# Routing weights of blocks 1 to 3: spread over the partitions by DMA into SBUF instead of by TensorE products into PSUM

## The chip, the cores and the metric

The kernel runs on one core of a Trainium2 chip. The metric is the device time of one execution in microseconds (us). Before the change it is 316.9 us, the median of three runs (316.78 to 317.34). Five engines work side by side and meet only at semaphores: TensorE (PE, with its weight loads as PEld), VectorE (DVE), ScalarE (ACT), GpSimd (POOL) and SyncE (SP), which here only issues DMAs.

## The reference

One layer over 2048 tokens of width 512: an embedding, a gated linear recurrence over the sequence, and a mixture of eight small experts of which each token uses two. All of it is float32. The part that matters here is the last:

```python
scores = jax.nn.softmax(jnp.einsum('bsh,he->bse', x, G), axis=-1)
value, indices = jax.lax.top_k(scores, TOPK)                 # TOPK = 2 of E = 8
onehot = jax.nn.one_hot(indices, E, dtype=value.dtype)
w = jnp.einsum('bsk,bske->bse', value, onehot)
gate = jax.nn.silu(jnp.einsum('bsh,efh->bsef', x, gate_w))
up = jnp.einsum('bsh,efh->bsef', x, up_w)                    # F = 64 features per expert
out = jnp.einsum('bsef,bse,ehf->bsh', gate * up, w, down_w)
lr = jnp.einsum('bsh,erh->bser', x, lora_A)                  # R = 16
out = out + LORA_SCALE * jnp.einsum('bser,bse,ehr->bsh', lr, w, lora_B)
```

## The kernel before

The tokens are cut into four blocks (0 to 3) of 512. A product of two float32 tensors is made of three TensorE products of rounded parts (high times high, high times low, low times high; lines 263 to 265 in `split_product`), each 128x128 weights by 512 columns.

For a block, `experts(b)` handles the 8 x 64 = 512 expert features in four chunks c = 0 to 3 of 128 features (two experts each) and the LoRA features in a fifth, `LORA`. The order is `ORDER = (0, 1, 2, LORA, 3)`. The features lie on the partitions and the 512 tokens along the row. For each chunk TensorE makes the gate and the up product (12 matmuls each) in PSUM banks `ring0` to `ring3`, ScalarE takes a tanh of the gate (`silu`), VectorE multiplies gate (`silu_gate`, line 1079), up (`silu_up`, line 1086) and the routing weight (`weigh`, line 1096) into `prod`, ScalarE rounds the product to its high part (`high_prod`, line 722) and VectorE makes the low part (`low_prod`, line 1102). Then `down` multiplies by the down weights, one product of 15 matmuls for each of four groups of 128 tokens j = 0 to 3, into banks `rows`. For j = 0 and 1 (`first_downs`), the first four chunks of both go first, and the fifth, chunk 3, of both after that; each chunk waits for its low part.

The routing weights start as a table of 128 tokens by 8 experts. VectorE makes it in 21 small steps (`route_steps`), and its last two write the high and the low part side by side into `route_w`. `turn_weights` transposes it on TensorE (line 393), ScalarE copies the result from PSUM into `weights_T` (`copy_weights`, line 744), and `spread(bank, c)` multiplies it by a 0/1 selector (line 370), so that each of 128 partitions of a PSUM bank gets the row of its own expert: the multiplier that `weigh(b, c)` needs. There are five such products for a block, 20 in all. The factor 0.5 of the silu sits in the selector.

The order on every engine is written out by hand. In block b's expert stage VectorE also runs the recurrence (`recur`, lines 1001 and 1006) of block b + 1, between the steps of the chunks. VectorE works in order, so whatever stands behind a waiting `weigh` waits too. SyncE issues the weight loads, and then the stores of finished rows (line 257), in order. In blocks 1 and 2 `turn_weights` stands behind the first gate product, and in blocks 0 and 3 behind the second.

Of the kernel before, what the change touches and what calls it, by code (L numbers as in the profile page):

```python
# [12 lines left out]
P = 128  # L13
# [3 lines left out]
BT = 512  # L17
# [23 lines left out]

EARLY = (1, 2)
BANK_GATE, BANK_UP = ((0, 3, 3, 2), (0, 3, 2, 3)), ((1, 2, 2, 0), (1, 0, 3, 0))
BANK_SPREAD, BANK_LORA = ((0, 1, 0, 1, 3), (2, 1, 0, 1, 2)), 1
# [4 lines left out]
def tower_program(nc, ids, tok_emb, codebook, proj, w_in, a_param, router, w_ffn,  # L49
                  identity, selector, rank, out):  # L50
    ctx = ExitStack()
    with ctx:
# [48 lines left out]
        route_w = sb("route_w", [P, TT, P], F32R)  # L101

        logits_T = prod[:, 2, :]
        weights_T = xg_hi[:, 3, :]
        proj_raw = chan[:, 0, :]
# [27 lines left out]
        spread_done = sem("spread_done")  # L133
        lora_done = sem("lora_done")
# [77 lines left out]

        def back_bank(b, t):
# [18 lines left out]
        def _(sp):  # L232
# [28 lines left out]
        def _(pe):  # L261
# [54 lines left out]
            def turn_back(b, t):  # L316
                if t == 0:
                    pe.wait_ge(scanned, KC * (b + 1))
                    if b == 0:
# [70 lines left out]
            def turn_weights(b):  # L390
                pe.wait_ge(routed, ROUTE * (b + 1))
                for j in range(TT):
                    mm = pe.transpose(turn[0][:, j * P:(j + 1) * P],
                                      route_w[:, j, :].bitcast(F32), ident[:, :])
                mm.then_inc(weights_turned, 1)

            def experts(b):
                early = b in EARLY
                gates_of, ups_of = BANK_GATE[early], BANK_UP[early]

                def gate_part(c):
                    if b == 0:
                        pe.wait_ge(ffn_lo_ready, c + 1)
                    expert(b, c, 0, gates_of[c])

                def up_part(c):
                    expert(b, c, 1, ups_of[c])

                def spread_to(c):
                    spread(BANK_SPREAD[early][c], c)  # L410

                def gates_read(m):

                    if b < NB - 1:
                        pe.wait_ge(tanh_done, 2 * KC * (b + 1) + m + 5)

                gates_read(0)
                gate_part(0)
                gates_read(1)
                if early:  # L420
                    turn_weights(b)
                    up_part(0)
                    gates_read(2)
                    pe.wait_ge(weights_T_ready, b + 1)
                    spread_to(0)
                    gates_read(3)
                    gate_part(1)
                    pe.wait_ge(gate_used, KC * b + 1)
                    up_part(1)
                    pe.wait_ge(up_used, KC * b + 1)  # L430
                    spread_to(1)
                    pe.wait_ge(weighted, GC * b + 1)
                    gate_part(2)
                    pe.wait_ge(gate_used, KC * b + 2)
                    up_part(2)
                    pe.wait_ge(up_used, KC * b + 2)
                    spread_to(2)
                else:
                    up_part(0)
                    gates_read(3)  # L440
                    gate_part(1)
                    turn_weights(b)
                    gates_read(2)
                    up_part(1)
                    pe.wait_ge(weights_T_ready, b + 1)
                    pe.wait_ge(gate_used, KC * b + 1)
                    spread_to(0)
                    pe.wait_ge(up_used, KC * b + 1)
                    spread_to(1)
                    pe.wait_ge(gate_used, KC * b + 2)  # L450
                    gate_part(2)
                    pe.wait_ge(up_used, KC * b + 2)
                    up_part(2)
                    pe.wait_ge(weighted, GC * b + 1)
                    spread_to(2)
                pe.wait_ge(weighted, GC * b + 2)
                if b == 0:
                    pe.wait_ge(ffn_lo_ready, KC + 1)
                for k in range(KC):
                    la = slice(LA + k * P, LA + (k + 1) * P)  # L460
                    mm = split_product(ring[BANK_LORA][:, :], ffn_hi[:, la], ffn_lo[:, la],
                                       x2_hi[:, k, :], x2_lo[:, k, :], k == 0, k == KC - 1)
                mm.then_inc(lora_done, 1)
                pe.wait_ge(gate_used, KC * b + 3)
                spread_to(LORA)
                pe.wait_ge(up_used, KC * b + 3)
                gate_part(3)
# [3 lines left out]
                pe.wait_ge(weighted, GC * b + 3)  # L471
                up_part(3)
                pe.wait_ge(lora_copied, b + 1)
                spread_to(3)
# [130 lines left out]
            experts(0)  # L605
# [14 lines left out]
            gate(2, 5)  # L620
            project(3, 0)
            turn_logits(1)
            gate(2, 6)
            project(3, 2)
            gate(2, 7)
            experts(1)
# [15 lines left out]
            gate(3, 7)  # L642
            experts(2)
# [6 lines left out]
        def _(act):  # L650
# [9 lines left out]
            def full_1(b, j):  # L660

                if j == 0 and b > 1:
                    act.wait_ge(gated, KC * b)

# [869 lines left out]
```

## Time and profile before

| | |
|---|---|
| median of 3 runs | 316.9 us |
| the profiled execution's own time | 317.46 us |
| its span, first to last instruction | 315.7 us |
| PE busy | 300.3 us, 95% |
| DVE / ACT / POOL busy | 70% / 44% / 21% |
| mean granted TensorE clock | 0.995 of full speed |

Busy time says how long an engine had an instruction in flight, not that this work set the end. That is read from the chain of waits and from the timeline. Consecutive matmuls overlap in the records: a matmul's record lasts about 0.39 us, and the next begins 0.227 us after it began. So the time that a matmul costs is read from the distance of the starts. Stretches are given in us from the start of the span.

### The profile page before, as it was taken

What the parts mean: (1) busy time and instruction counts of PE and PEld (TensorE: products, weight loads), DVE (VectorE), ACT (ScalarE), POOL (GpSimd) and SP (SyncE); (2) the same over time, 40 slices, a digit from 0 to 9 for tenths busy, and PEclk for the clock granted to TensorE, in tenths of its full rate; (3) what the DMA queues carried; (4) which work ended last, traced back from release to release, by engine and by line L of the source; (5) the groups of instructions that cost most, each with busy time, mean ns of one, the idle gap of its engine ahead of it and who ended that gap; (6) DMA issues with size and microseconds to landing.
All of it is one profiled execution on the core that took longest, in us unless ns stands there. A gap on an engine that the chain in (4) does not pass through costs nothing.

```text
span 315.7 us, 4012 instructions
## 1 busy us (share of the span) xinstructions
PE 300.3 (95%) x1494; PEld 250.5 (79%) x1494; DVE 219.6 (70%) x448; ACT 137.5 (44%) x220; POOL 66.0 (21%) x70
## 2 busy tenths in 40 slices
PE   4679999989999999999999999999999999999996
PEld 3569988768887788888888888888888888888874
DVE  4786889969879858661999838641769887346521
ACT  4365799947644313344393303234592302113200
POOL 6878075287020000370020000100000011000000
PEclk9979999999999999999999999999999999999999
DMA  6434710051000002020000001100000002000011
GB/s 187 127 100 138 257 68 6 0 147 44 1 2 1 0 0 102 33 86 2 0 1 2 1 0 66 69 0 0 2 0 0 2 1 100 2 33 0 0 64 71
DMA packets 6739, 13.54 MB, mean 43 GB/s; under 512 B 1754, under 2 KB 2089, under 8 KB 6720
## 3 DMA queue, kind: packets, MB, share of 16 engines
q1 hardware_dynamic: 4496, 10.05, 9.4%
q0 software_dynamic: 1792, 2.91, 3.4%
q10 hardware_dynamic: 432, 0.33, 0.3%
q8 instruction: 12, 0.20, 0.3%
q14 instruction: 7, 0.06, 0.1%
HBM read 10.90 MB, written 4.19 MB: 48 GB/s over the span
## 4 chain that ended last, share of the span: by engine, by line
PE 77%; POOL 7%; issue 7%; DVE 5%; DMA 1%; ACT 1%; POOLq 0%; DVEq 0%
PE ring L263 16%; PE ring L265 16%; PE ring L264 16%; PE rows L263 6%; PE rows L265 6%; PE rows L264 6%; PE turn L298 4%; POOL hidden L1407 2%; PE turn L378 2%; POOL latents L1407 2%; PE ring L370 1%; PE ring L327 1%; PE rows L292 1%; PE rows L291 1%; DMA latents<-codebook,image_idx 1%
## 5 line engine op out<-in xcount | busy, mean ns | idle before, releaser
L263 PE MATMUL ring<-x_hi,ffn_hi 128*128 128x512 f32 x144 | 57.0, 396 | 0.5 <-DVE prod L1096 0.2
L265 PE MATMUL ring<-x_hi,ffn_lo 128*128 128x512 f32 x144 | 56.3, 391 | 0.0
L264 PE MATMUL ring<-x_lo,ffn_hi 128*128 128x512 f32 x144 | 56.1, 390 | 0.0
L1430 POOL TENSOR_SCALAR rstd<-moments 128x4 f32<-128x4 f32 (+1 forms) x10 | 4.9, 491 | 174.6 <-DVE moments L934 174.5
L263 PE MATMUL ring<-xg_hi,win_hi 128*128 128x512 f32 (+1 forms) x108 | 41.0, 380 | 0.1
L264 PE MATMUL ring<-xg_lo,win_hi 128*128 128x512 f32 (+1 forms) x108 | 39.6, 367 | 0.0
L265 PE MATMUL ring<-xg_hi,win_lo 128*128 128x512 f32 (+1 forms) x108 | 39.6, 367 | 0.0
L722 ACT ACTIVATE xg_hi<-prod 128x512 fp32r<-128x512 f32 x20 | 12.6, 630 | 48.2 <-DVE prod L1096 48.2
L263 PEld LDWEIGHTS ring<-x_hi,ffn_hi 128*128 128x128 f32 x144 | 27.1, 188 | 6.7 <-DVE prod L1096 0.7
L263 PE MATMUL rows<-ffn_hi,xg_hi 128*128 128x512 f32 x80 | 31.9, 399 | 0.1
L265 PEld LDWEIGHTS ring<-x_hi,ffn_lo 128*128 128x128 f32 x144 | 27.0, 188 | 5.8
L264 PEld LDWEIGHTS ring<-x_lo,ffn_hi 128*128 128x128 f32 x144 | 27.1, 188 | 5.5
L265 PE MATMUL rows<-ffn_hi,xg_lo 128*128 128x512 f32 x80 | 31.2, 390 | 0.0
L264 PE MATMUL rows<-ffn_lo,xg_hi 128*128 128x512 f32 x80 | 31.2, 390 | 0.0
L1108 DVE TENSOR_TENSOR hidden<-hidden,rows 128x512 f32<-128x512 f32 x16 | 11.0, 687 | 18.8 <-PE rows L265 18.8
L950 DVE TENSOR_SCALAR normed<-hidden,moments,rstd 128x512 f32<-128x512 f32 x32 | 18.4, 606 | 8.2 <-POOL rstd L1433 8.2
L263 PEld LDWEIGHTS ring<-xg_hi,win_hi 128*128 128x128 f32 x108 | 20.4, 188 | 3.7 <-DVE xg_lo L957 0.7
L265 PEld LDWEIGHTS ring<-xg_hi,win_lo 128*128 128x128 f32 x108 | 20.3, 188 | 3.5
L264 PEld LDWEIGHTS ring<-xg_lo,win_hi 128*128 128x128 f32 x108 | 20.4, 189 | 2.9
L1407 POOL DMA_INDIRECT latents<-codebook,image_idx x16 | 20.9, 1307 | 5.5 <-issue 4.2
L1006 DVE TENSOR_TENSOR_SCAN chan<-decay,carry,chan 128x512 f32<-128x512 f32 x16 | 20.6, 1285 | 0.6
L931 DVE BATCH_NORM_STATS2 stats<-hidden 128x6 f32<-128x512 f32 x32 | 20.5, 681 | 0.0
(160 smaller groups left out, 579.0 us busy)
## 6 DMA issues: line engine op xcount, KB each, us to landing
out<-hidden SPq DMA_DIRECT2D x16, 256.0 KB, 2.0
decay<-w_in SPq DMA_DIRECT2D x2, 512.0 KB, 5.0
x_full<-w_in SPq DMA_DIRECT2D x2, 512.0 KB, 3.9
x_full<-w_ffn SPq DMA_DIRECT2D x2, 512.0 KB, 3.8
hidden<-w_ffn SPq DMA_DIRECT2D x2, 512.0 KB, 4.5
prod<-w_ffn SPq DMA_DIRECT2D x2, 512.0 KB, 4.6
prod<-w_ffn SPq DMA_DIRECT2D x2, 256.0 KB, 4.3
chan<-proj ACTq DMA_DIRECT2D x1, 256.0 KB
```

What stands on the lines that cost most here:

```text
L263: pe.matmul(acc, w_hi, x_hi, start=first, stop=False)
L264: pe.matmul(acc, w_hi, x_lo, start=False, stop=False)
L265: return pe.matmul(acc, w_lo, x_hi, start=False, stop=last)
L298: mm = pe.transpose(bank[:, c * P:(c + 1) * P], normed[:, j % 2, c * P:(c + 1) * P], ident[:, :])
L378: mm = pe.matmul(turn[0][:, :], router_w[:, k * 2 * E:k * 2 * E + P], x[:, k, :], start=(x is x2_hi and k == 0), stop=(x is x2_lo and k == ...
L722: act.activation(xg_hi[:, c, :], prod[:, c % 3, :], ACT.Copy)\
L931: dve.bn_stats(stats[:, t, :], row(b, t)).then_inc(done, 1)
L950: dve.tensor_scalar(normed[:, j % 2, :], row(b, j), moments[:, j, 0:1], rstd[:, j, :], ALU.subtract, ALU.mult)\
L1006: dve.tensor_tensor_scan(chan[:, c, :], decay[:, c, :], chan[:, c, :], initial=carry[:, c, :], op0=ALU.mult, op1=ALU.add)\
L1108: dve.tensor_tensor(row(b, j), row(b, j), rows[j % 2][:, :], ALU.add)\
L1407: pool.indirect_dma_start(out=dst(j), out_offset=None, in_=table, in_offset=bass.IndirectOffsetOnAxis(ap=idx[:, t:t + 1], axis=0), bounds_ ...
L1430: pool.tensor_scalar(rstd[:, first:last, :], moments[:, first:last, 1:2], EPS, None, ALU.add).then_inc(done, 1)
```

## The change

In blocks 1 to 3 the five selector products go. ScalarE copies the 16 useful rows of the transposed table (rows 0 to 7 the weight times 0.5, rows 8 to 15 the weight) from PSUM into 16 partitions of `latents` (`weights_raw`), and SyncE issues five DMAs per block from there, each of which writes 128 partitions x 512 floats, 256 KB: chunk c reads two partitions 64 times each, and LORA reads eight partitions 16 times each. The destinations are `x_full` (chunks 0 to 3) and half of `normed` (LORA). `weigh` waits for the DMA of its chunk and multiplies by the SBUF tile. Block 0 is as before. With the PSUM banks freed, gate and up products of blocks 1 to 3 take other banks and wait less for one another. The routing chain of blocks 1 and 2 is moved forward: `turn_logits(1)` stands ahead of a projection, the exp ahead of two others on ScalarE, the route steps ahead of other VectorE work, and `turn_weights` and `copy_weights` ahead of the first gate product.

```diff
         @block.sync
+            def spread(b, c):
+                if c == 0:
+                    sp.wait_ge(weights_T_ready, b + 1)
+                    if b < NB - 1:
+                        sp.wait_ge(gated, KC * (b + 2))
+                if c == LORA:
+                    sp.wait_ge(x2_turned, TT * (b + 1))
+                    src = weights_raw[E:2 * E, :].unsqueeze(1).to_broadcast([E, R, BT])
+                else:
+                    src = weights_raw[2 * c:2 * c + 2, :].unsqueeze(1).to_broadcast([2, F, BT])
+                sp.dma_start(spread_to(c), src).then_inc(spread_in[c], 16)
+
             for b in range(NB):
+                if b:
+                    for c in ORDER:
+                        spread(b, c)
                 for t in range(TT):
                     sp.wait_ge(finished, TT * b + t + 1)
                     sp.dma_start(out[TT * b + t], row(b, t)).then_inc(stored, 16)
...
         @block.tensor
+            def experts(b):
+                gates_read(b, 0)
+                gate_part(b, 0)
+                gates_read(b, 1)
+                up_part(b, 0)
+                if b == NB - 1:
+                    turn_weights(b)
+                gates_read(b, 2)
+                gate_part(b, 1)
+                gates_read(b, 3)
+                up_part(b, 1)
+                pe.wait_ge(gate_used, KC * b + 1)
+                gate_part(b, 2)
+                pe.wait_ge(up_used, KC * b + 1)
+                up_part(b, 2)
+                pe.wait_ge(gate_used, KC * b + 2)
+                lora(b)
+                pe.wait_ge(up_used, KC * b + 2)
+                gate_part(b, 3)
...
         @block.scalar
             def copy_weights(b):
...
+                    act.wait_ge(latents_split, 2 * (NB + 1))
+                    act.wait_ge(weighted, GC * b)
+                    act.activation(weights_raw, turn[0][0:2 * E, :], ACT.Copy)\
+                        .then_inc(weights_T_ready, 1)
...
         @block.vector
             def weigh(b, c):
...
-                dve.wait_ge(spread_done, GC * b + AT[c] + 1)
-                dve.tensor_tensor(slot, slot, ring[BANK_SPREAD[b in EARLY][c]][:, :],
-                                  ALU.mult)\
-                    .then_inc(weighted, 1)
+                if b == 0:
+                    dve.wait_ge(spread_done, AT[c] + 1)
+                    spread = ring[BANK_SPREAD[c]][:, :]
+                else:
+                    dve.wait_ge(spread_in[c], 16 * b)
+                    spread = spread_to(c)
+                dve.tensor_tensor(slot, slot, spread, ALU.mult).then_inc(weighted, 1)
```

How the instructions stand now is shown at two places. First TensorE in block 1, from the transpose of the routing weights to the first down product. Before (L370 is the selector product, `ring` and `rows` are PSUM banks; lines left out are matmuls of the gate, up and LoRA products):

```order
L393 MATMUL turn0<-ident,route_w 128x128 [waits routed,tanh_done]
...
L370 MATMUL ring2<-xg_hi,select 128x512 [waits weights_T_ready,tanh_done]
L263 MATMUL ring3<-x2_hi,ffn_hi 128x512 [waits tanh_done]
...
L370 MATMUL ring1<-xg_hi,select 128x512 [waits up_used]
L263 MATMUL ring2<-x2_hi,ffn_hi 128x512 [waits weighted]
...
L370 MATMUL ring1<-xg_hi,select 128x512 [waits lora_copied]
L263 MATMUL rows0<-ffn_hi,xg_hi 128x512 [waits prod_lo_ready,embedded]
```

And now, the first row of each product (L418 is the transpose, L286 the first matmul of a product):

```order
L418 MATMUL turn0<-ident,route_w 128x128 [waits routed]
...
L286 MATMUL ring0<-x2_hi,ffn_hi 128x512 [waits gate_used]
...
L286 MATMUL ring1<-x2_hi,ffn_hi 128x512 [waits up_used]
...
L286 MATMUL ring2<-x2_hi,ffn_hi 128x512 [waits gate_used]
...
L286 MATMUL rows0<-ffn_hi,xg_hi 128x512 [waits prod_lo_ready,embedded]
```

No selector product is left, and the transpose stands ahead of the first gate product. No gate or up product waits for `weighted` (a finished `weigh`) any more; what still does so, through the low parts, is the down product.

Second SyncE, from the last weight loads to the stores of block 1. Before:

```order
L253 DMA prod<-w_ffn 128x1024 [waits select_ready]
L253 DMA prod<-w_ffn 128x512
L253 DMA prod<-w_ffn 128x1024 [waits ffn_lo_ready]
L253 DMA prod<-w_ffn 128x512 [waits ffn_lo_ready]
L257 DMA out<-hidden 128x512 [waits finished] x16
```

And now:

```order
L280 DMA out<-hidden 128x512 [waits finished] x4
L272 DMA x_full<-latents 128x1x512 [waits gated,weights_T_ready]
L272 DMA x_full<-latents 128x1x512 x2
L272 DMA normed<-latents 128x1x512 [waits x2_turned]
L272 DMA x_full<-latents 128x1x512
L280 DMA out<-hidden 128x512 [waits finished] x4
```

Five DMAs stand between the stores of block 0 and those of block 1, and the same five ahead of the stores of blocks 2 and 3. The one of chunk 3 is the last of its five.

## Rows read from the trace of the kernel before

**Rows 1.** The page: busy time by engine, and the chain of waits.
```profile
PE 300.3 (95%) x1494; PEld 250.5 (79%) x1494; DVE 219.6 (70%) x448; ACT 137.5 (44%) x220; POOL 66.0 (21%) x70
...
PE 77%; POOL 7%; issue 7%; DVE 5%; DMA 1%; ACT 1%; POOLq 0%; DVEq 0%
```

**Rows 2.** Windows, from block 1's gates to the end; columns stand above.
```profile
core 0: us, PE busy (x) PEld busy (x) DVE busy (x) ACT busy (x) POOL busy (x), PEclk, DMA share, GB/s
127.00:316.00 189.00, 185.40 (x898) 154.00 (x896) 116.85 (x237) 65.57 (x107) 14.32 (x17) 1.00 0.06 22
```

**Rows 3.** Timeline of PE at a selector product: start, duration, instruction.
```profile
168.03 0.40 PE L265 MATMUL ring<-x_hi,ffn_lo 128*128 128x512 f32 x1
168.26 0.40 PE L370 MATMUL ring<-xg_hi,select 128*128 128x512 f32 x1
168.49 0.39 PE L263 MATMUL ring<-x_hi,ffn_hi 128*128 128x512 f32 x1
```

**Rows 4.** Timeline of block 1: last tanh of the gates, then DVE.
```profile
156.90 0.60 ACT L694 ACTIVATE decay<-ring 128x512 f32<-128x512 f32 x1 [3.03 <-PE ring L265]
...
157.18 0.19 DVE L1072 TENSOR_TENSOR route_w<-route,route_w 128x32 fp32r<-128x32 f32 x1
163.57 0.69 DVE L1096 TENSOR_TENSOR prod<-prod,ring 128x512 f32<-128x512 f32 x1
...
183.57 0.69 DVE L1096 TENSOR_TENSOR prod<-prod,ring 128x512 f32<-128x512 f32 x1
184.96 0.69 DVE L1102 TENSOR_TENSOR xg_lo<-prod,xg_hi 128x512 fp32r<-128x512 f32 x1 [0.70 <-ACT xg_hi L722]
```

**Rows 5.** Timeline of PE where chunk 3 enters the down product, blocks 1, 2, 3.
```profile
188.25 0.39 PE L263 MATMUL rows<-ffn_hi,xg_hi 128*128 128x512 f32 x1
...
259.78 0.39 PE L263 MATMUL rows<-ffn_hi,xg_hi 128*128 128x512 f32 x1
...
303.78 0.39 PE L263 MATMUL rows<-ffn_hi,xg_hi 128*128 128x512 f32 x1
```

**Rows 6.** Timeline of block 2: last tanh; weigh and what follows; down.
```profile
226.63 0.60 ACT L694 ACTIVATE decay<-ring 128x512 f32<-128x512 f32 x1 [2.12 <-PE ring L265]
...
254.21 0.69 DVE L1096 TENSOR_TENSOR prod<-prod,ring 128x512 f32<-128x512 f32 x1
...
256.23 0.66 DVE L1102 TENSOR_TENSOR xg_lo<-prod,xg_hi 128x512 fp32r<-128x512 f32 x1
...
261.94 0.48 PE L263 MATMUL rows<-ffn_hi,xg_hi 128*128 128x512 f32 x1
```

**Rows 7.** Timeline of block 3: copy of the weights; first and last weigh.
```profile
280.97 0.59 ACT L744 ACTIVATE xg_hi<-turn 128x512 fp32r<-128x512 f32 x1
...
284.37 0.68 DVE L1096 TENSOR_TENSOR prod<-prod,ring 128x512 f32<-128x512 f32 x1
...
299.10 0.69 DVE L1096 TENSOR_TENSOR prod<-prod,ring 128x512 f32<-128x512 f32 x1
```

**Rows 8.** DMA issues on the page: count, KB each, us from issue to landing.
```profile
out<-hidden SPq DMA_DIRECT2D x16, 256.0 KB, 2.0
```

**Rows 9.** Windows with all 16 DMA engines busy (columns as rows 2).
```profile
38.00:40.00 2.00, 2.00 (x11) 1.65 (x10) 2.00 (x4) 1.91 (x3) 0.00 (x0) 1.00 1.02 419
191.00:192.00 1.00, 1.00 (x11) 1.00 (x10) 1.00 (x2) 0.67 (x2) 0.00 (x0) 1.00 1.02 381
```

**Rows 10.** Windows where the granted clock fell (columns as rows 2).
```profile
16.00:18.00 2.00, 0.44 (x2) 0.20 (x2) 1.34 (x4) 0.38 (x1) 1.67 (x4) 1.00 0.33 99
18.00:20.00 2.00, 1.71 (x10) 1.57 (x11) 1.68 (x4) 1.01 (x2) 1.70 (x2) 0.79 0.52 119
20.00:22.00 2.00, 2.00 (x8) 1.60 (x8) 2.00 (x4) 2.00 (x5) 1.55 (x2) 0.50 0.41 155
22.00:24.00 2.00, 2.00 (x17) 2.00 (x16) 2.00 (x6) 1.98 (x4) 1.40 (x2) 0.86 0.05 9
```

More of the change, by code:

```diff
@@ L133, in tower_program @@
         spread_done = sem("spread_done")
+        spread_in = [sem(f"spread_in{c}") for c in range(GC)]
         lora_done = sem("lora_done")
@@ L211, in turn_1_bank, with spread_to @@
             return rows[j - 2] if b < 2 and j >= 2 else turn[j % 2]
+        def spread_to(c):
+            return normed[:, 1, :] if c == LORA else x_full[:, c, :]
         def back_bank(b, t):
@@ L393, in turn_weights @@
                     mm = pe.transpose(turn[0][:, j * P:(j + 1) * P],
-                                      route_w[:, j, :].bitcast(F32), ident[:, :])
+                                      route_w[:, j, :], ident[:, :])
                 mm.then_inc(weights_turned, 1)
[L397 to L456, printed above, removed]
@@ L457, in experts, with lora @@
+            def lora(b):
                 if b == 0:
@@ L467, in experts, with gate_part, up_part, gates_read @@
-                gate_part(3)
+            def gate_part(b, c):
+                if b == 0:
+                    pe.wait_ge(ffn_lo_ready, c + 1)
+                expert(b, c, 0, BANK_GATE[b > 0][c])
+            def up_part(b, c):
+                expert(b, c, 1, BANK_UP[b > 0][c])
+            def gates_read(b, m):
+                if b < NB - 1:
+                    pe.wait_ge(tanh_done, 2 * KC * (b + 1) + m + 5)
+            def experts_0():
+                gates_read(0, 0)
+                gate_part(0, 0)
+                gates_read(0, 1)
+                up_part(0, 0)
+                gates_read(0, 3)
+                gate_part(0, 1)
+                turn_weights(0)
+                gates_read(0, 2)
+                up_part(0, 1)
+                pe.wait_ge(weights_T_ready, 1)
+                pe.wait_ge(gate_used, 1)
+                spread(BANK_SPREAD[0], 0)
+                pe.wait_ge(up_used, 1)
+                spread(BANK_SPREAD[1], 1)
+                pe.wait_ge(gate_used, 2)
+                gate_part(0, 2)
+                pe.wait_ge(up_used, 2)
+                up_part(0, 2)
+                pe.wait_ge(weighted, 1)
+                spread(BANK_SPREAD[2], 2)
+                pe.wait_ge(weighted, 2)
+                lora(0)
+                pe.wait_ge(gate_used, 3)
+                spread(BANK_SPREAD[LORA], LORA)
+                pe.wait_ge(up_used, 3)
+                gate_part(0, 3)
+                pe.wait_ge(weighted, 3)
+                up_part(0, 3)
+                pe.wait_ge(lora_copied, 1)
+                spread(BANK_SPREAD[3], 3)
@@ L663, in full_1 @@
                     act.wait_ge(gated, KC * b)
+                if j == 0 and b > 2:
+                    act.wait_ge(weighted, GC * (b - 1))
                 act.wait_ge(x1_lo_ready, TT * b + j + 1)
@@ L765, in experts @@
                 act.wait_ge(prod_lo_ready, GC * b + 2)
-                act.activation(prod[:, LORA % 3, :], ring[BANK_LORA][:, :], ACT.Copy)\
+                act.activation(prod[:, LORA % 3, :], ring[BANK_LORA[b > 0]][:, :], ACT.Copy)\
                     .then_inc(lora_copied, 1)
```

74 lines of the change are left out of this document (42 added, 32 removed).

## Prediction

> **What bounds the kernel now.** I read the page first: PE is busy for 95% of the span, and 77% of the chain that ended last is PE [rows 1]. Busy time alone proves little, so I asked for the windows: from 127 us to the end PE is busy 185.4 of 189 us at full clock [rows 2]. The timeline says the same: in blocks 1 to 3 each matmul starts about 0.227 us after the one before, and nowhere after 127 us is there a hole that a wait explains. TensorE bounds the part that the change touches. An instruction taken off it is worth its full time, as long as nothing new makes it wait. So two questions remain: what fifteen products cost, and whether fifteen DMAs arrive as early as the products did.
>
> **What is removed.** A selector product costs the distance between the starts around it: 168.26 to 168.49, 0.23 us [rows 3]. Fifteen go (five in each of blocks 1 to 3): 15 x 0.23 = 3.45 us. The transposes of the table stay. The 512 columns of the copy on ACT stay, and `weigh` reads SBUF instead of PSUM at the same width (0 assumed, at most 0.1 us each way, 15 times, and DVE is busy only 117 of the 189 us [rows 2]). The moved steps I count at nothing: they are the same instructions in another order, and turning the weights ahead of the first gate product costs PE nothing if the table is ready. In block 1 it was ready at 157.4 [rows 4] with 1.2 us of additions and 0.7 us of gating ahead of or between the steps; now one of those stands behind, the logits turn 0.9 us earlier, and I get 155.7 against some 156.6, just ahead of the last tanh [rows 4], at which PE arrives. If that cover is gone, it costs the difference, under 1 us.
>
> **When the DMAs can start.** SP waits for the copy of the weights and, in blocks 1 and 2, for the last `gate_x`. Block 1: the last tanh ends at 157.5 [rows 4], the copy takes 0.6 [rows 7], the last `gate_x` ends near 158.15; start 158.2. Block 2 in the same way: tanh ends at 227.2 [rows 6], start 227.8. Block 3: the copy stays behind the tanh of chunk 1, and ends at 281.6 [rows 7].
>
> **What one DMA costs.** Trace before has no copy from SBUF to SBUF and none that repeats its source, so I bound it. The nearest by size is the store, 256 KB from 128 partitions: 2.0 us from issue to landing [rows 8]. Of that 0.7 us is moving (381 GB/s [rows 9]), 1.3 us fixed. This is the lower end, 2.0 us. But the store reads 128 partitions, and rows 9 show all 16 DMA engines at work (share 1.02). The new DMAs read 2 partitions, by a pattern of 2 x 64 repeats. If the work is divided along that outer count, two engines do it, one per partition. An engine moved 419/16 = 26.2 GB/s [rows 9], so two need 262 KB / 52.4 = 5.0 us. If both, reading neighbouring partitions, also get no more than the path of one engine, it is 262/26.2 = 10.0 us; at the 381 GB/s of the store 11.0 us. The five DMAs of a block go through the same queue: four chunks on the same two engines add up, and LORA (8 partitions, 32.8 KB per engine) adds 1.25 us ahead of chunk 3. Chunk 3 thus lands 2 to 4 us, 1.3 + 20 + 1.25 = 22.6 us, or 1.3 + 40 + 1.25 = 42.6 us after the start.
>
> I take the last. The rows nearest to it are those of one engine: in rows 9 each engine reads or writes 8 partitions of its own at 24 to 26 GB/s, and no row shows two engines getting more out of a place of SBUF than one gets.
>
> [...]
>
> **What then waits.** In blocks 1 and 2 chunk 3 must pass weigh, high part, low part before its down product.
> - Block 1: lands 158.2 + 42.6 = 200.8. From weigh to low part 183.57 to 185.65 [rows 4], 2.1 us. PE takes chunk 3 at 202.9 instead of 188.25 [rows 5]: +14.6.
> - Block 2: 227.8 + 42.6 = 270.4; here two statistics stand between, 254.21 to 256.89 [rows 6], 2.7 us; 273.1 against 259.78 [rows 5]: +13.3. Behind it DVE still has two additions, two normalisations, statistics and a `finish` before PE may start the third token group: 4.3 us instead of the 261.94 - 259.78 = 2.2 us of before [rows 5, 6]: +2.1. Together +15.4.
> - Block 3: 281.6 + 42.6 = 324.2, + 2.1 = 326.3 against 303.78 [rows 5]: +22.5. Nothing lies beside it.
>
> The 3.45 us saved is inside these waits and is not taken off again. Sum: 52.5 us. PE is idle for 10 to 20 us in each block. Early in the kernel, after a stretch with PE busy 0.44 of 2 us, the granted clock fell to 0.5 (1.2 GHz) and came back: 0.79, 0.50, 0.86 over three windows of 2 us [rows 10], which is 1.7 us of work lost. Three times: 5 us. 317.5 + 52.5 + 5 = 375.0 for the profiled execution, which lay 0.6 above the median of the runs: **374 us**.
>
> **Rivals.**
> 1. *Two engines, each at its own rate* (5.0 to 5.5 us a chunk). Chunk 0 lands in block 1 at 164.5 instead of the 163.57 that weigh needs [rows 4]; the later chunks gain on their need, and chunk 3 lands at 181, ahead of the end of its up product. Blocks 1 and 2 keep their 2.3 us. Block 3 has no such time: 281.6 + 22.6 + 2.1 = 306.3 against 303.78, +2.5; at 5.5 us a chunk +4.6. Net +0.2 to +2.3: 317 to 319 us. For it: rows 9 give no sign of a shared path. Against: neighbouring partitions.
> 2. *Faster: all 16 engines work on each DMA*, at 2.0 us like the store [rows 8]. Then all five land within 5 us; chunk 0 of block 3 at 283.6, before its weigh at 284.37 [rows 7]. The 3.45 us are gained whole: 313.5 us. For it: all large DMAs of before are spread so. Against: none of them has an outer count of 2. It decides for faster as soon as a chunk takes under about 4.8 us.
> 3. *Something between*, for example a shared path at half again one engine's rate, 6.7 us a chunk. Blocks 1 and 2 lose a us or two, and block 3 9 us: about 328 us.
>
> **How the numbers follow.** 0.55 for the forecast, 0.20 for rival 1, 0.19 for rival 2, 0.06 for rival 3. The forecast's own range is 364 (9.2 us a chunk) to 386 (11.0 us a chunk). To hold 8 in 10 the whole range reaches from 316.8, which takes in most of rival 1, to 384. Within 0.2%, 0.6 us, is what this measurement can't tell from no change. Faster gets rival 2 and a little of rival 1, 0.20; same gets the low part of rival 1, 0.07; slower the rest, 0.73.
>
> **What would show it.** Steps right: 15 fewer L370 products; in the expert stages of blocks 1 to 3 a DMA share near 2/16 = 0.12 for 40 us with about 26 GB/s; DVE's `weigh` waiting for the DMA in `x_full`; chunks landing 10 us apart; PE idle 10 us or more ahead of chunk 3's down product, with a lower granted clock behind it. A share near 1 for under 1 us per DMA would show rival 2, and 0.12 with 50 GB/s rival 1. The forecast is wrong if weigh does not wait.

## The result: 377.4 us instead of 317.1 us

The changed kernel takes 377.38 us, the median of four runs (376.68 to 377.83), against 317.12 us for the kernel before in the same session (four runs, 316.78 to 317.68). The ratio is 1.1907 [1.1885, 1.1928]. The forecast was 374.0 us. Its mechanism is the one that the runs show, but two of its terms were mis-sized, in opposite directions, and TensorE waits at other places than it named; this is taken apart below.

### The profile after

The page of the changed kernel: busy time by engine; granted TensorE clock in 40 slices; the chain of waits; the new DMA's issues.

```profile
PE 312.7 (83%) x1479; PEld 255.8 (68%) x1479; DVE 218.9 (58%) x448; ACT 136.7 (36%) x220; POOL 64.5 (17%) x70
...
PEclk9699999999999999999887999999858999966779
...
PE 40%; DMA 25%; SPq 14%; DVE 8%; issue 6%; POOL 5%; ACT 2%; ACTq 0%; POOLq 0%; DVEq 0%
...
x_full<-latents SPq DMA_DIRECT2D x12, 256.0 KB
```

Against [rows 1] PE has fifteen instructions fewer (1479 for 1494), and its share of the chain falls from 77% to 40%. DMA (1% before) and the DMA issues of SyncE (SPq, absent before) hold 39% together. PE's busy time is not smaller but 12.4 us larger. That is no added work: where the granted clock is lower, the same matmul lasts longer (0.63 us in the record at a clock of 0.51, in block 3 behind chunk 3, for 0.39 us at 1.00), and the clock row dips in slices 20 to 22, 29 to 31 and 36 to 39, once in each block from 1 to 3.

The windows of the same kernel, from block 1's gates to the end, and then the stretches of the three blocks in which the DMAs run. Columns as in rows 2: length, busy time of each engine with its instructions, granted clock, DMA share, GB/s.

```profile
127.00:374.80 247.80, 197.50 (x874) 159.44 (x872) 115.78 (x237) 64.66 (x107) 14.33 (x17) 0.90 0.13 33
156.00:203.00 47.00, 35.56 (x132) 27.16 (x130) 24.16 (x40) 14.32 (x22) 1.72 (x2) 0.89 0.14 29
242.00:290.00 48.00, 34.93 (x148) 28.38 (x147) 23.71 (x39) 14.71 (x22) 0.00 (x1) 0.86 0.14 28
314.00:361.00 47.00, 26.71 (x95) 20.46 (x93) 10.26 (x16) 5.37 (x10) 0.00 (x0) 0.78 0.14 28
```

From 127 us to the end it was 189 us with 3.6 us of PE idle [rows 2]; now it is 247.8 us with 50.3 us idle. The three stretches hold 11.4, 13.1 and 20.3 us of that. And in all three 0.14 of the DMA engines' time is busy, about 2 of 16, at 28 to 29 GB/s. With all sixteen at work the rows of before had 381 to 419 GB/s [rows 9]. The packets say the same. A store of before is 128 packets of 2 KB and 16 under 512 B (two stores from 190 to 193 us: 288 packets, 32 of them under 512 B), so one small packet for each of its 16 engines, if that is how they are to be counted. The stream of block 1 (156.7 to 202 us) has 640 of 2 KB and 16 under 512 B in its queue: 4 x 2 + 8, as it would be with two engines for a chunk and eight for LORA. The forecast had put this as a condition; here it is measured.

What waited, in the view of waits: engine, tile and line, releaser, us in all, times, longest.

```profile
DVE prod L1144 <- DMA x_full<-latents: 71.2, 12, 9.9
...
PE ring L286 <- DVE prod L1122: 21.7, 4, 13.6
...
PE rows L286 <- DVE xg_lo L1148: 13.6, 6, 4.2
...
PE turn L352 <- DVE chan L1042: 11.2, 2, 10.6
```

The first row is the cause. L1144 is `weigh`, and each of its twelve chunks waits for its DMA. The other three are how PE comes to feel it: not in one wait but in three kinds. VectorE works in order, and while it sits at a `weigh`, nothing behind it runs. So `silu_up` (L1122) does not free the PSUM banks for the next products, the low part (L1148) does not come for the down product, and the recurrence (L1042) does not give the tiles that PE transposes.

The timeline of VectorE, `weigh` alone: start, duration, instruction, in brackets the idle time before it. Block 1, the last chunk of block 2, then block 3.

```profile
169.13 0.69 DVE L1144 TENSOR_TENSOR prod<-prod,x_full 128x512 f32<-128x512 f32 x1 [6.88 <-DMA x_full<-latents]
179.95 0.69 DVE L1144 TENSOR_TENSOR prod<-prod,x_full 128x512 f32<-128x512 f32 x1 [4.41 <-DMA x_full<-latents]
190.50 0.69 DVE L1144 TENSOR_TENSOR prod<-prod,x_full 128x512 f32<-128x512 f32 x1 [6.03 <-DMA x_full<-latents]
193.82 0.69 DVE L1144 TENSOR_TENSOR prod<-prod,normed 128x512 f32<-128x512 f32 x1
201.43 0.69 DVE L1144 TENSOR_TENSOR prod<-prod,x_full 128x512 f32<-128x512 f32 x1 [3.42 <-DMA x_full<-latents]
...
287.81 0.69 DVE L1144 TENSOR_TENSOR prod<-prod,x_full 128x512 f32<-128x512 f32 x1 [2.15 <-DMA x_full<-latents]
...
327.12 0.69 DVE L1144 TENSOR_TENSOR prod<-prod,x_full 128x512 f32<-128x512 f32 x1 [9.93 <-DMA x_full<-latents]
338.09 0.69 DVE L1144 TENSOR_TENSOR prod<-prod,x_full 128x512 f32<-128x512 f32 x1 [8.89 <-DMA x_full<-latents]
348.16 0.69 DVE L1144 TENSOR_TENSOR prod<-prod,x_full 128x512 f32<-128x512 f32 x1 [6.67 <-DMA x_full<-latents]
...
359.43 0.69 DVE L1144 TENSOR_TENSOR prod<-prod,x_full 128x512 f32<-128x512 f32 x1 [5.88 <-DMA x_full<-latents]
```

Where the brackets name the DMA, the wait ended with the landing, so the start is the landing time. Only LORA (`normed`) had no wait. The landings stand 10.1 to 11.3 us apart. The first `weigh` of block 1 stood at 163.57, the last at 183.57 [rows 4]; now they are at 169.13 and 201.43. So what is late is not so much the first DMA as the rate.

The issues of SyncE in the same kernel (start, how long the issues held SP; x3 is three issues in a row). The first row of each block gives the start of the stream.

```profile
156.71 7.50 SPq L272 DMA_DIRECT2D x_full<-latents  x3
164.25 6.67 SPq L272 DMA_DIRECT2D normed<-latents  x1
170.96 7.66 SPq L272 DMA_DIRECT2D x_full<-latents  x1
...
243.16 3.33 SPq L272 DMA_DIRECT2D x_full<-latents  x3
246.54 15.78 SPq L272 DMA_DIRECT2D normed<-latents  x1
...
314.80 8.41 SPq L272 DMA_DIRECT2D x_full<-latents  x3
```

From the first issue to the landing of chunk 3 it is 44.7 us in block 1 (156.71 to 201.43), 44.65 in block 2 (243.16 to 287.81) and 44.6 in block 3 (314.80 to 359.43). This is one constant, whatever else the block does.

Where PE takes chunk 3 into the down product in blocks 1, 2 and 3, the counterparts of [rows 5], and ahead of block 2's the one long wait of PE there:

```profile
203.56 0.51 PE L286 MATMUL rows<-ffn_hi,xg_hi 128*128 128x512 f32 x1 [1.51 <-DVE xg_lo L1148]
...
279.21 0.47 PE L352 MATMUL turn<-ident,chan 128*128 128x128 f32 x1 [10.62 <-DVE chan L1042]
...
291.03 0.39 PE L286 MATMUL rows<-ffn_hi,xg_hi 128*128 128x512 f32 x1
...
361.57 0.79 PE L286 MATMUL rows<-ffn_hi,xg_hi 128*128 128x512 f32 x1 [2.88 <-DVE xg_lo L1148]
```

Against 188.25, 259.78 and 303.78 they are 15.3, 31.25 and 57.8 us late. The end of the span is 59.1 us late (374.8 for 315.7).

These four distances are all too small by the same 1.27 us. Up to about 148 us TensorE runs the same instructions in the same order in both kernels, and yet the first `weigh` of block 0 does not stand at the same time, before and after:

```profile
95.04 0.68 DVE L1096 TENSOR_TENSOR prod<-prod,ring 128x512 f32<-128x512 f32 x1
...
93.77 0.68 DVE L1144 TENSOR_TENSOR prod<-prod,ring 128x512 f32<-128x512 f32 x1
```

In the seven profiled executions of the experiments below it stands anywhere from 93.96 to 96.47 us. So this is scatter between executions, from their first 30 us, and no effect of the change. Counted from block 0, chunk 3 is 16.6, 32.5 and 59.1 us late and the end 60.4 us late; the medians of the runs lie 60.3 us apart.

### The profile page after: what moved, and what is told of

It is laid out like the page before. It is cut to its first block, busy times and chain, and to the rows that moved or that the text cites. A ratio compares the mean times of both kernels' runs of the same rounds, so it can differ in the third digit from the quotient of the medians.

```text
span 374.8 us, 3995 instructions
## 1 busy us (share of the span) xinstructions
PE 312.7 (83%) x1479; PEld 255.8 (68%) x1479; DVE 218.9 (58%) x448; ACT 136.7 (36%) x220; POOL 64.5 (17%) x70
## 4 chain that ended last, share of the span: by engine, by line
PE 40%; DMA 25%; SPq 14%; DVE 8%; issue 6%; POOL 5%; ACT 2%; ACTq 0%; POOLq 0%; DVEq 0%
DMA x_full<-latents 22%; SPq L272 14%; PE ring L286 7%; PE ring L288 7%; PE ring L287 7%; PE rows L286 4%; PE rows L287 3%; PE rows L288 3%; PE turn L321 3%; PE turn L403 2%; DMA latents<-codebook,image_idx 2%; DVE stats L967 2%; POOL hidden L1454 2%; DMA ap_sb<-a_param 1%; POOL latents L1454 1%
## 5 line engine op out<-in xcount | busy, mean ns | idle before, releaser
L286 PE MATMUL ring<-x_hi,ffn_hi 128*128 128x512 f32 x144 | 60.1, 417 | 22.2 <-DVE prod L1122 21.7
L287 PE MATMUL ring<-x_lo,ffn_hi 128*128 128x512 f32 x144 | 58.5, 407 | 0.0
L288 PE MATMUL ring<-x_hi,ffn_lo 128*128 128x512 f32 x144 | 58.2, 404 | 0.0
L1144 DVE TENSOR_TENSOR prod<-prod,x_full 128x512 f32<-128x512 f32 x12 | 8.3, 693 | 71.2 <-DMA x_full<-latents 71.2
L286 PEld LDWEIGHTS ring<-x_hi,ffn_hi 128*128 128x128 f32 x144 | 28.5, 198 | 30.4 <-DVE prod L1122 23.4
L286 PE MATMUL rows<-ffn_hi,xg_hi 128*128 128x512 f32 x80 | 35.6, 445 | 14.8 <-DVE xg_lo L1148 13.6
L286 PE MATMUL ring<-xg_hi,win_hi 128*128 128x512 f32 (+1 forms) x108 | 40.9, 379 | 0.1
L287 PE MATMUL rows<-ffn_lo,xg_hi 128*128 128x512 f32 x80 | 34.1, 426 | 0.0
L288 PE MATMUL rows<-ffn_hi,xg_lo 128*128 128x512 f32 x80 | 33.9, 423 | 0.0
L288 PEld LDWEIGHTS ring<-x_hi,ffn_lo 128*128 128x128 f32 x144 | 28.5, 198 | 6.5
L286 PEld LDWEIGHTS rows<-ffn_hi,xg_hi 128*128 128x128 f32 x80 | 16.7, 209 | 21.3 <-DVE xg_lo L1148 16.5
L286 PEld LDWEIGHTS ring<-xg_hi,win_hi 128*128 128x128 f32 x108 | 20.3, 188 | 3.7 <-DVE xg_lo L993 0.7
L288 PEld LDWEIGHTS ring<-xg_hi,win_lo 128*128 128x128 f32 x108 | 20.3, 188 | 3.5
L1042 DVE TENSOR_TENSOR_SCAN chan<-decay,carry,chan 128x512 f32<-128x512 f32 x16 | 20.6, 1285 | 0.6
```

Source lines behind the costliest of these rows:

```text
L286: pe.matmul(acc, w_hi, x_hi, start=first, stop=False)
L287: pe.matmul(acc, w_hi, x_lo, start=False, stop=False)
L288: return pe.matmul(acc, w_lo, x_hi, start=False, stop=last)
L1042: dve.tensor_tensor_scan(chan[:, c, :], decay[:, c, :], chan[:, c, :], initial=carry[:, c, :], op0=ALU.mult, op1=ALU.add)\
L1144: dve.tensor_tensor(slot, slot, spread, ALU.mult).then_inc(weighted, 1)
```

## The experiments

Two questions were put to the chip. The first was what makes a chunk slow. Theory **P** (the place) is the one of the forecast: engines that read neighbouring partitions share one path, and its rate counts. Theory **R** (few engines) is that it is their number, or the repeating of a source row by each, and not the place. R's 159 ns a packet is the rate of the changed kernel itself: in its stream of block 1 the queue's 656 packets took 14.4% of the time of 16 engines over 45.3 us, which is 104.4 us. P's 26 GB/s is one engine's rate in [rows 9]. The second was how the 60 us are made up: whether the blocks' shares simply add (**S**), and how much of it is TensorE's clock (**K**: the 5 us of the forecast; **L**: much less).

### One DMA for each expert: sixteen engines on the same place

```diff
-                    src = weights_raw[2 * c:2 * c + 2, :].unsqueeze(1).to_broadcast([2, F, BT])
+                    for h in range(2):
+                        src = weights_raw[2 * c + h:2 * c + h + 1, :].unsqueeze(1).to_broadcast([1, F, BT])
+                        sp.dma_start(spread_to(c)[h * F:(h + 1) * F, :], src).then_inc(spread_in[c], 16)
+                    return
```

> Each chunk's DMA (source 2 partitions x 64 repeats) is cut in two, one per expert: source 1 partition x 64 repeats, destination 64 partitions. [...] Theory P (neighbouring partitions share one path of about 26 GB/s, however many engines read): a chunk still takes about 10.5 us, packets of 2 KB take far longer than 159 ns because up to 16 engines wait for one path, and the kernel stays at 377 us, within 3. Rival R (a packet from SBUF to SBUF costs 159 ns on an engine wherever it reads; two engines are simply few): a chunk takes 8 packets x 159 ns = 1.3 us plus the fixed 1.3, and the kernel falls to about 314 us.

The 8 packets of R are 128 packets over sixteen engines. That sixteen would work was the author's assumption; the run shows it.

Measured: 360.58 us (358.74 to 361.45), ratio 1.1357 [1.1325, 1.1388]. The window of block 1's stream in this run (columns as above):

```profile
159.00:197.00 38.00, 30.31 (x118) 23.68 (x117) 22.11 (x37) 12.94 (x19) 1.71 (x2) 0.88 0.83 35
```

The DMA share is now 0.83 instead of 0.14, and the stream (158.5 to 198 us) has 136 packets under 512 B instead of 16, which is 8 x 16 for the chunks and 8 for LORA. So the work is in fact spread over the engines, and yet the rate is 35 GB/s instead of 29. R needed 314 us and falls: six times the busy engine time buys a fifth more bytes a second. A packet takes 0.65 us on the mean (776 packets in 79.3% of the time of 16 engines over 39.5 us), four times the 159 ns, as P said and R did not. The timeline of `weigh` in block 3 of this run:

```profile
318.46 0.69 DVE L1147 TENSOR_TENSOR prod<-prod,x_full 128x512 f32<-128x512 f32 x1 [9.41 <-DMA x_full<-latents]
327.57 0.69 DVE L1147 TENSOR_TENSOR prod<-prod,x_full 128x512 f32<-128x512 f32 x1 [7.03 <-DMA x_full<-latents]
337.06 0.69 DVE L1147 TENSOR_TENSOR prod<-prod,x_full 128x512 f32<-128x512 f32 x1 [6.09 <-DMA x_full<-latents]
```

The landings are 9.1 and 9.5 us apart, 28 to 29 GB/s for a chunk's 262 KB. P's number for this run missed by 16 us, far more than its margin of 3; that the place counts is left standing, that its rate is the same however many engines read is not. I had expected the same time as the changed kernel's, as if two engines already filled the path. They don't: more engines on the same place get a chunk through in some 9.3 us instead of 10.5.

### Two engines, the two rows on different places

The table's rows are put four partitions apart, and the LORA rows behind them in the same way. The ACT copy is 64 partitions high instead of 16. The two lines of `route_steps` that write the table are strided to match.

```diff
-        weights_raw = latents[0:2 * E, :, :, :].rearrange("e s t q -> e (s t q)")
+        weights_raw = latents[0:8 * E, :, :, :].rearrange("e s t q -> e (s t q)")
...
-                    src = weights_raw[2 * c:2 * c + 2, :].unsqueeze(1).to_broadcast([2, F, BT])
+                    src = weights_raw[8 * c:8 * c + 8:4, :].unsqueeze(1).to_broadcast([2, F, BT])
```

> The rows of the table are put four partitions apart (expert e on partition 4e, for LORA on 32 + 4e), by writing route_w with a stride of four columns; the DMAs stay as they are, two engines per chunk. Theory P (the path is shared by neighbouring partitions): the two engines no longer share, a 2 KB packet takes 84 ns as in the stores, a chunk 64 x 84 ns = 5.4 us instead of 10.8, and by the sum of the prediction's rival 1 the kernel takes 317 to 320 us. Rival R (a packet from SBUF to SBUF costs 159 ns wherever it reads): 377 us, packets unchanged.

The 84 ns a packet of P is an estimate from the stores: sixteen engines with 2 KB packets at 381 to 419 GB/s [rows 9] need 78 to 86 ns for each.

Measured: 319.24 us (318.67 to 319.86), ratio 1.006 [1.0041, 1.0079]. Windows of block 1's and block 3's streams:

```profile
158.00:185.00 27.00, 27.00 (x121) 22.34 (x120) 23.05 (x38) 12.94 (x19) 1.71 (x2) 1.00 0.14 50
283.00:305.00 22.00, 19.21 (x77) 14.91 (x75) 8.71 (x13) 4.43 (x8) 0.00 (x0) 0.92 0.15 55
```

The same number of DMAs, the same repeats and the same DMA share (0.14), but 50 GB/s instead of 29. From 158 to 184 us 656 packets took 14.1% of the time of 16 engines, 89 ns each instead of 159. The timeline of `weigh` in block 3 of this run:

```profile
286.74 0.69 DVE L1144 TENSOR_TENSOR prod<-prod,x_full 128x512 f32<-128x512 f32 x1 [4.74 <-DMA x_full<-latents]
292.14 0.69 DVE L1144 TENSOR_TENSOR prod<-prod,x_full 128x512 f32<-128x512 f32 x1 [3.31 <-DMA x_full<-latents]
297.41 0.69 DVE L1144 TENSOR_TENSOR prod<-prod,x_full 128x512 f32<-128x512 f32 x1 [1.88 <-DMA x_full<-latents]
```

A chunk now takes 5.3 to 5.4 us, half of what it took. Of what the DMAs do, nothing but the place of the rows was changed, so the place is shown to be the cause, and R, which wanted 377 us, falls a second time. This run is also rival 1 of the prediction, built: PE is never idle in block 1's stream, block 3 alone loses a few us, and the total lies at the upper end of that rival's 317 to 319 us. Together the runs have 25 to 29 GB/s with the two rows next to each other, 24.9 from two engines ((44.65 - 2.55) / 4 = 10.5 us a chunk, below) and 28 to 29 from sixteen, and 50 GB/s with the rows four partitions apart. How many neighbouring partitions share a place, no run shows.

### All 128 partitions read

Every one of the fifteen DMAs reads all 128 partitions of `latents` once, as the store does. The multipliers are then not the routing weights; all instructions, sizes and waits are as in the changed kernel.

```diff
-                sp.dma_start(spread_to(c), src).then_inc(spread_in[c], 16)
+                sp.dma_start(spread_to(c), all_raw).then_inc(spread_in[c], 16)
```

> All fifteen DMAs keep place, size and semaphores, but each reads 128 partitions, one row for each destination partition, as a store does; the weights that arrive are therefore not the routing weights, and the kernel's time alone is of interest. Both theories: 16 engines, each reading its own partitions, 2.0 us from issue to landing (R: 2.6 us), no weigh waits, and the 3.45 us of the fifteen products are gained whole: 313.6 us, between 313 and 314.5. If the order of the other steps costs something by itself, it is above that.

Measured: 314.24 us (313.35 to 315.24), ratio 0.9899 [0.9879, 0.9919], which is 2.9 us under before. In this run `weigh` has no wait for a DMA at all; the chunks' DMAs land 2.6 us after their issue and those of LORA 2.5 us, and the stream of block 1 has 80 packets under 512 B, 5 x 16. So everything else in the change (the new order, the new banks, the copy into 16 partitions, the SBUF operand of `weigh`) costs nothing that can be seen beside the fifteen products saved, and the 63.1 us between 314.24 and 377.38 belong to the source pattern of the DMAs.

### Block 3 alone, block 1 alone

As the last run, but the real source pattern in one block only; the other two blocks read 128 partitions, and their multipliers are again other data.

```diff
-                sp.dma_start(spread_to(c), src).then_inc(spread_in[c], 16)
+                sp.dma_start(spread_to(c), all_raw if b < 3 else src).then_inc(spread_in[c], 16)
```

> Blocks 1 and 2 get the quick DMAs that read 128 partitions (their multipliers are then wrong), block 3 keeps the slow ones. Theory S (each block's wait adds by itself, and block 3 has nothing beside it): in the changed kernel the time from chunk 3 of block 2 to the end grew by 26.6 + 1.3 = 27.9 us, and the quick DMAs elsewhere gain 2.3: 317.2 + 27.9 - 2.3 = 342.8 us, within 2. Rival T (much of the loss sits in blocks 1 and 2, and block 3 only inherits a lower clock or late rows from them): below 338 us.

Measured: 341.46 us (341.07 to 341.73), ratio 1.0742 [1.0699, 1.0786]. The second run has `b > 1` for `b < 3`:

> Only block 1 keeps the slow DMAs; blocks 2 and 3 read 128 partitions (wrong multipliers there). Theory S: chunk 3 of block 1 entered its down product 15.3 us later than before in the changed kernel, and blocks 2 and 3 gain 2.3: 317.2 + 15.3 - 2.3 = 330.2 us, within 2. With f1 this leaves 377.4 - 314.0 - 28.8 - 16.2 = 18.4 us for block 2. Rival T: if the waits hide one another, it is below 328 or the sum of the three parts misses by over 3 us.

Measured: 332.1 us (330.63 to 332.72), ratio 1.044 [1.0389, 1.0491]. Against 314.24 us block 3 costs 27.2 us and block 1 17.9 us. What is left for block 2 is 63.1 - 27.2 - 17.9 = 18.0 us. The trace of the changed kernel has 31.25 - 15.3 = 15.95 us in block 2 up to chunk 3, and 1.5 us more behind it. Both are against the kernel before, which also has 1.15 us of selector products in each block; with them block 2 has 18.6 us. S stands as far as it was tested, in that a block's cost alone is what it is beside the others, within the 2 us by which the runs differ from their expectations. Block 2 alone was not run, so its share is a difference.

Counted from the first `weigh` of block 0 to the end, the profiled executions have 216.9 us with all partitions read (96.47 to 313.4), 244.5 us with block 3 alone (95.38 to 339.9), 236.5 us with block 1 alone (94.09 to 330.6) and 281.0 us in the changed kernel. By this block 3 costs 27.6 us alone, as it does beside the others (25.1 + 1.3 + 1.15). Block 1 costs 19.6 us alone and 16.6 + 1.15 = 17.8 us beside the others. Most of that gap is the clock behind the wait for chunk 3 in block 1, here first in the changed kernel and then with block 1 alone:

```profile
203.50:207.50 4.00, 3.94 (x29) 3.62 (x30) 2.55 (x5) 1.45 (x3) 0.00 (x0) 1.00 0.34 128
...
203.50:207.50 4.00, 3.62 (x11) 2.95 (x12) 1.71 (x3) 0.00 (x0) 0.00 (x0) 0.57 0.14 52
```

At 1.00 the matmuls start 0.23 us apart, at the low clock 0.43 us. The profile gives the clock as a share alone, so the prediction's 1.2 GHz for half of it is not read there; what was measured is 0.43 us for 512 columns, 1.2 columns a ns. From the first of them to the first transposes of the next stage it is 1.5 us in the one execution (203.56 to 205.06) and 2.6 us in the other (203.88 to 206.46). The transposes behind them are slow too (the first eight have 1.55 us in the record for 1.04), and in all 1.6 us are lost.

### TensorE kept busy during the waits

Transposes of the identity into a free part of `turn1` are put ahead of PE's waits in blocks 1 to 3 of the changed kernel, 14 to 110 in a place (some of the places are shown), so that PE has work while it would be idle.

```diff
+            def fill(n):
+                for _ in range(n):
+                    pe.transpose(turn[1][:, 0:P], ident[:, :], ident[:, :])
...
+                fill((0, 22, 22, 110)[b])
                 pe.wait_ge(gate_used, KC * b + 2)
                 lora(b)
...
                 if b == NB - 2:
+                    fill(85)
                     turn_back(b + 1, 0)
```

> The changed kernel with idle stretches of TensorE filled: ahead of the waits of blocks 1 to 3, transposes of the identity into a free PSUM bank, some 80% of each gap long, so that they end before the wait does. Theory K (as the prediction had it, a low clock after each gap costs 5 us): the granted clock stays at full speed and the kernel falls to about 372 us. Rival L (most slow matmuls lie ahead of a later wait, and only those of block 2 at 279 to 283 us and of block 3 at 361.6 to 365 us lie on the path, 1.6 and 1.5 us): 374 to 375 us. If a filler is longer than its gap, the kernel is slower than 377.

Measured: 376.2 us (375.58 to 377.0), ratio 1.1848 [1.1798, 1.1899], 1.2 us under the changed kernel's 377.38. The ranges of the two touch. The granted clock of the whole execution goes up from 0.927 to 0.982. Windows behind the waits of blocks 3 and 2, of the changed kernel first:

```profile
361.50:363.50 2.00, 1.93 (x5) 1.55 (x6) 0.26 (x2) 0.00 (x0) 0.00 (x0) 0.51 0.00 0
363.50:365.50 2.00, 2.00 (x7) 1.57 (x6) 1.13 (x2) 0.00 (x0) 0.00 (x0) 0.64 0.34 128
...
279.00:281.00 2.00, 1.79 (x9) 1.79 (x10) 1.52 (x4) 0.41 (x1) 0.00 (x0) 0.50 0.15 34
```

And with the added transposes:

```profile
361.50:363.50 2.00, 1.67 (x7) 1.06 (x7) 0.94 (x3) 0.00 (x0) 0.00 (x0) 1.00 0.00 0
363.50:365.50 2.00, 2.00 (x9) 1.63 (x10) 0.62 (x1) 0.00 (x0) 0.00 (x0) 1.00 0.60 224
...
279.00:281.00 2.00, 1.58 (x8) 1.58 (x9) 1.73 (x4) 0.20 (x1) 0.00 (x0) 0.50 0.12 27
```

In block 3, where in the changed kernel's trace the slow clock lies on the path to the end, it is gone: 0.51 and 0.64 became 1.00 and 1.00. In block 2 it is still there, so the run doesn't remove the whole term. K's 5 us is too much all the same: what was removed at the end is worth 1.2 us. L's 374 to 375 us was missed too, by 1.2 us on the other side, since it counted on the spell in block 2 going as well and on its lying on the path. In block 2 the slow spell lies behind the 10.62 us wait at 279.21 and ahead of chunk 3, whose low part was ready at 290.5. PE took it at 291.03, so in this execution the spell can have cost at most 0.5 us there.

### The table made wide before the DMA

The version that the first runs point to. VectorE's last two route steps write each weight 16 times side by side, so that the transpose gives a table of 128 partitions, 16 for each expert. A chunk's DMA then reads 32 partitions four times each. The LORA features need just these 128 rows, so their `weigh` reads the table itself and no DMA is left for them; the factor 2 that they lack goes into the ACT copy of the LORA product.

```diff
-                if c == LORA:
-                    sp.wait_ge(x2_turned, TT * (b + 1))
-                    src = weights_raw[E:2 * E, :].unsqueeze(1).to_broadcast([E, R, BT])
-                else:
-                    src = weights_raw[2 * c:2 * c + 2, :].unsqueeze(1).to_broadcast([2, F, BT])
+                if c == LORA:
+                    return
+                src = weights_raw[32 * c:32 * c + 32, :].unsqueeze(1).to_broadcast([32, 4, BT])
...
-                        dve.tensor_scalar(route_w[:, :, 0:E], rt[7], 0.5, None, ALU.mult)\
+                        dve.tensor_scalar(
+                            route_w[:, :, 0:64].rearrange("p t (e r) -> p t e r", r=R),
+                            rt[7][:, :, 0:4].unsqueeze(3).to_broadcast([P, TT, 4, R]),
+                            0.5, None, ALU.mult)\
```

> VectorE's last two routing steps write each expert's weight 16 times side by side, so that the transposed table stands on 128 partitions (expert e on 16e to 16e+15). ScalarE copies all of it to SBUF, a chunk's DMA reads 32 partitions 4 times each, and LORA needs no DMA at all: its multiplier is the table itself, with the factor 2 in the scale of ScalarE's copy of the LoRA product. Theory P: 32 partitions hold several groups that do not share a path, 16 engines work; a chunk lands about 2.5 us after its issue; no weigh waits; 313.6 us, within 1, faster than before by about 1.1%. Rival R: 8 packets x 159 ns = 1.3 us a chunk, the same time. If reading from 32 partitions were still bound to one path, 10 us a chunk and over 370 us. The two routing steps are about 0.2 us longer each.

That the 32 partitions hold several places was the author's assumption; what it rests on in the runs is the two rows four partitions apart, with 50 GB/s for 29.

Measured: 313.99 us (six runs, 313.52 to 315.06), ratio 0.9904 [0.9887, 0.9922] against before. The page of this kernel: busy time, clock, and the issues of the DMA with their us to landing.

```profile
PE 296.0 (95%) x1479; PEld 246.2 (79%) x1479; DVE 220.1 (71%) x448; ACT 136.8 (44%) x220; POOL 65.3 (21%) x70
...
PEclk9699999999999999999999999999999999999999
...
x_full<-latents SPq DMA_DIRECT2D x12, 256.0 KB, 4.7
```

And of its waits, the only one for these DMAs:

```profile
DVE prod L1152 <- DMA x_full<-latents: 1.5, 1, 1.5
```

The instruction counts are those of the changed kernel (PE 1479, DVE 448), and it beats both kernels. A DMA lands 4.7 us after its issue (the median of twelve; four are issued in a row), where P had 2.5 us. The stream of block 1 (158 to 170 us) has 64 packets under 512 B, 4 x 16, and from 158 to 164 us a DMA share of 0.69 with 150 GB/s: sixteen engines work, and they get three times what the two rows four partitions apart gave. The one wait left, 1.5 us, is at chunk 0 of block 3, where the stream starts latest against its need. The 3.1 us gained are the fifteen products (15 x 0.23 = 3.45 us), as nearly as the intervals can tell.

## Why the prediction held, step by step

- **The removal, 3.45 us.** Right. PE has fifteen instructions fewer, and with the DMAs made fast the kernel is 2.9 us (all partitions) and 3.1 us (wide table) under before. Counted from block 0's first `weigh` to the end it is 216.9 and 217.1 us against 220.7, so 3.7 and 3.6 us. Also right: the gain lies inside the waits, and the moved steps cost nothing that shows.
- **Two engines, one path.** Right, and shown from both sides: the DMA share is 0.14, a chunk has two small packets, putting the rows apart brings 319 us, and sixteen engines on the same place only 361 us. Not right is that the path gives one rate whoever reads: two engines got 24.9 GB/s out of it and sixteen 28 to 29.
- **The start of the stream.** Forecast 158.2 in block 1, measured 156.71, which counted from block 0 is 158.0: right within 0.2 us. (The last tanh stands at 155.62 instead of 156.90, which is the scatter of 1.27 us and no shorter way.) In block 2 it was right: 227.8 plus the 15.3 us of delay so far is 243.1, measured 243.16. In block 3 281.6 + 31.25 = 312.9 was due, and it is 314.80. About 1.5 us of this is delay that came in behind chunk 3 of block 2. The rest is that TensorE now transposes the weights ahead of chunk 1's gate product and no longer behind it. So ScalarE's tanh of chunk 1, and the copy right behind it, come 0.5 us later: 5.94 us behind the tanh of chunk 0 (307.77 to 313.71), before 5.44 us.
- **The cost of a chunk, 10.0 us. This term was too small.** From the first issue to chunk 3 the forecast was 42.6 us, and it is 44.65. With the 1.3 us fixed and the 1.25 us of LORA taken off, a chunk is (44.65 - 2.55) / 4 = 10.5 us, that is 24.9 GB/s. The two terms taken off are the prediction's own and no row shows them apart, but the landings with no LORA between them stand 10.1 to 11.0 us apart, which agrees. I had given the path the 26.2 GB/s of one engine at its best [rows 9], where the lower row of the same group, 381 GB/s or 11.0 us a chunk, stood in my own text as the other end. The 2.05 us too few count once in each block.
- **Chunk 3 enters the down product.** Counted from block 0. Block 1: +16.6 us against +14.6 (2.05 more of stream). Block 2: +15.95 at chunk 3, and 1.5 us more by the first products of block 3, against +15.4. Block 3: 59.1 - 15.95 - 16.6 - 1.5 = 25.1 against +22.5 (2.05 of stream and 0.5 of the copy). Sum 59.1 against 52.5.
- **Where PE waits.** The place was wrong. I looked for 10 us or more of idle time right ahead of chunk 3's down product. There it is 1.51 us in block 1, none in block 2 and 2.88 us in block 3. The idle time stands earlier, at the PSUM banks (longest 13.6 us) and in block 2 at the transposes of the recurrence (10.62 us), which is queued on VectorE behind chunk 2's `weigh`. I had named what stands behind chunk 3's `weigh`, and not what stands behind the ones before it. The price hardly changes, as the last landing still decides; in block 2 the two come due within 0.5 us of each other.
- **The clock, 5 us. This term was too large.** The clock does fall after the long waits, as forecast: 0.50 behind the 10.62 us of block 2 (279 to 281 us), 0.51 behind the 2.88 us of block 3 (361.5 to 363.5 us). But only what then lies on the path counts. In blocks 1 and 2 of this execution PE has slack until the next chunk lands, and the slow spell is inside the wait. After 361.57 us it costs 60.4 - 59.1 = 1.3 us, and keeping PE busy gained 1.2 us. This differs between executions: with block 1 alone the clock was still low behind that block's last wait, and 1.6 us came on top. Even with both the term stays under 5.

So 52.5 + 5 = 57.5 us was forecast and 59.1 + 1.3 = 60.4 us came. Waits 6.6 us too short and a clock term 3.7 us too large cancelled by more than half. That the total came within 1% is luck to that extent.

Of the rivals, the first was built and came out at the upper end of its price. The second, with the full gain, was not what this source pattern does, but is what the wide table does. That two engines could get one and a half times a single engine's rate from one place, the third, no run shows.

## What to carry to other kernels

The DMAs that spread a few SBUF rows over 128 partitions were limited by where the rows lay: 256 KB took 10.5 us from two neighbouring partitions, 5.3 us from two that lie four apart, and from 32 it landed 4.7 us after its issue. So before such a spread, let an engine with time to spare make the rows many. Here VectorE's last two route steps could write 16 copies in the same instruction, and took 0.29 instead of 0.18 us each. And when an in-order engine gets a new wait, list what is queued behind every one of its waits, not only behind the last; and count a lower clock only where the matmuls after the wait have nothing to wait for. Before subtracting the times of one trace from another's, compare a stretch that both kernels share: here it stood 1.27 us apart.

## What the runs showed of the hardware

- **A busy DMA engine is not a moving one.** One DMA for each expert kept the engines 0.83 busy at 35 GB/s; the changed kernel kept them 0.14 busy at 29 GB/s; rows apart gave 50 GB/s at 0.14. The share has to be read with the rate beside it.
- **Two engines don't fill the path that sixteen can.** With a chunk on two engines the place gave 24.9 GB/s, with the DMAs split over all of them 28 to 29 (9.1 and 9.5 us a chunk). Why, stays open.
- **An issue can hold its engine.** SyncE was held 6.67, 7.66 and 15.78 us by single DMA issues (above) while the stream ahead of them was still moving. Here nothing else stood in that queue until the stores, and the chunks kept landing 10 to 11 us apart. What an issue held like this costs to other work on the same engine, no run shows.
- **The clock behind one and the same wait can be high or low.** Behind the wait for chunk 3 of block 1 the granted clock was 1.00 in one execution and 0.57 in another, after waits of 1.51 and 1.88 us, with TensorE about as busy ahead of them (4.45 and 4.36 of the 7 us from 192). Why, stays open.
